# Half of the projection moved between the steps of a recurrence, with reciprocal roots on VectorE

## The edit

Four of the eight projections (groups 0 to 3) no longer wait for the end of the recurrence: their pieces are issued between the steps of groups 4 to 7, on all engines. For that the PSUM banks are shared out anew (a transposed x and the states have one bank each, the products two, the transposed parts one, and a second from group 4 on). Centring moves from GpSimd (and from VectorE for the last pair) to ScalarE. ScalarE's square root, VectorE's reciprocal and the factors between them become a reciprocal root of ten or so VectorE operations, the one that the layer norm's chain already used. The copies of the transposed parts and the high parts are done in halves on ScalarE. The loops over groups are unrolled on every engine. The repeat of the parts of the group before stands ahead of the factors of a group instead of inside them.

```diff
-        HR = sb("HR", [P, NH + TILES * 3])
+        HM, HF, HX = (sb(n, [P, NH]) for n in ("HM", "HF", "HX"))
...
+        def split_bank(j, k):
+            return 0 if j >= GROUPS // 2 and k % 2 else 7
...
+            last = E.scalar_tensor_tensor(dst, w, 1.5, dst, ALU.add, ALU.mult)
+            if done is None:
+                yield from chain.link(last)
+            else:
+                last.then_inc(done, 1)
...
+            modulate_pair(0)
+            clip_u(0)
+            clip_u(1)
+            scale_kv(0)
+            modulate_pair(1)
+            low_parts(0)
+            clip_u(2)
+            clip_u(3)
+            scale_kv(1)
+            low_parts(1)
+            scale_kv(2)
+            modulate_pair(2)
+            low_parts(2)
+            clip_u(4)
+            clip_u(5)
+            scale_kv(3)
+            low_parts(3)
+            modulate(6)
+            modulate(7)
+            scale_kv(4)
+            low_parts(4)
+            clip_u(6)
+            clip_u(7)
+            for j in (5, 6):
+                scale_kv(j)
+                low_parts(j)
+            scale_kv(7)
+            low_parts(7, (0,))
...
+            def centred_u(j):
+                par = j % 2
+                act.wait_ge(ln_ready, j // 2 + 1)
+                act.wait_ge(u_stored, nn(j - 1))
+                for k in range(TILES):
+                    n = slice(TILES * j + k, TILES * j + k + 1)
+                    ins = A.activation(U0[par][:, k, :], X1[:, j * GW + k * D:j * GW + (k + 1) * D], ACT.Identity, scale=LA[:, n], bias=LB[:, n])
+                    if k < TILES - 1:
+                        yield
+                ins.then_inc(u0_done, 1)
+                yield
...
+            def copy_uT(j):
+                A.activation(uT[j % 2][:, 0:UW], ps[:, 4, 0:UW], ACT.Copy)
+                yield
+                A.activation(uT[j % 2][:, UW:GW], ps[:, 4, UW:GW], ACT.Copy).then_inc(uT_copied, 1)
...
+            for i in range(GROUPS):
+                squared = square_heads(i - 5) if i >= 5 else iter(())
+                turned = copy_uT(i - 4) if i >= 4 else iter(())
+                parts = copy_d(i - 6) if i >= 6 else iter(())
+                centre = centred_pair((i - 3) // 2) if i >= 3 and i % 2 else iter(())
+                high = high_parts(i - 5) if i >= 5 else iter(())
+                for s in range(STEPS):
+                    act.wait_ge(rnn_mm, STEPS * i + s + 1)
+                    if s == 0:
+                        act.wait_ge(hT_ready, nn(i - 1))
+                    A.activation(hsT[i % 2][:, s * N:(s + 1) * N], ps[:, i % 2, s * N:(s + 1) * N], ACT.Tanh).then_inc(h_ready, 1)
+                    if s < 4:
+                        some(squared, 1)
+                    if s in (6, 7):
+                        some(turned, 1)
+                    if s in (4, 5, 9, 10, 12, 13):
+                        some(centre, 1)
+                    if s in (8, 11, 14, 15):
+                        some(parts, 2)
+                run(centre)
+                run(parts)
+                run(high)
+            act.wait_ge(w1T_ps, 1)
+            A.activation(w1T[:, :, 0:D], ps[:, 3, :].rearrange("p (c d) -> p c d", c=CHUNKS), ACT.Copy).then_inc(w1T_copied, 1)
+            A.activation(w1T[:, :, D], b1[:, :], ACT.Copy).then_inc(w1T_copied, 1)
+            run(square_heads(3))
+            act.wait_ge(gram_ps, 1)
+            A.activation(W1G[:, 0:D], ps[:, 3, 0:D], ACT.Copy).then_inc(gram_copied, 1)
+            A.activation(W1G[:, D:D + 1], ps[:, 3, D:D + 1], ACT.Copy, scale=2.0).then_inc(gram_copied, 1)
+            A.activation(B1S[:, :], ps[:, 3, D + 1:D + 2], ACT.Copy).then_inc(gram_copied, 1)
+            run(copy_uT(4))
+            run(copy_d(2, (0, 1)))
+            run(high_parts(3))
+            for j in range(4, GROUPS):
+                run(square_heads(j))
+                if j + 1 < GROUPS:
+                    run(copy_uT(j + 1))
+                run(copy_d(j - 2, (2, 3)))
+                if j == 4:
+                    for u in (6, 7):
+                        run(centred_u(u))
+                run(copy_d(j - 1, (0, 1)))
+                if j == 4:
+                    square_u(6)
+                    square_u(7)
+                run(high_parts(j))
+            run(copy_d(GROUPS - 2, (2, 3)))
+            run(copy_d(GROUPS - 1, (0,)))
+            run(copy_d(GROUPS - 1, (2,)))
...
+            def factors(j):
+                par = j % 2
+                dve.wait_ge(sqt_done, TILES * (j + 1))
+                dve.wait_ge(v_ready, j)
+                hs, tot = HS[:, 0:NH], HS[:, NH:]
+                V.reduce_sum(hs, SQT[:, :, :, :].rearrange("p a k (h d) -> p (a k h) d", d=HD), AX.X).then_inc(hs_ready, 1)
+                yield
+                dve.wait_ge(hs_ready, j + 1)
+                yield from hd.link(V.reduce_sum(tot, hs.rearrange("p (a h) -> p a h", h=H), AX.X))
+                yield from hd.link(V.tensor_scalar(tot, tot, 1.0 / (CLIP * BETA_UP) ** 2, 1.0 / BETA_UP ** 2, ALU.mult, ALU.max))
+                yield from hd.link(V.scalar_tensor_tensor(HM[:, :].rearrange("p (a h) -> p a h", h=H), hs.rearrange("p (a h) -> p a h", h=H), 1.0 / CLIP ** 2,
+                                                          tot.unsqueeze(2).broadcast_to([P, 3 * TILES, H]), ALU.mult, ALU.max))
+                yield from rsqrt(V, HF[:, :], HM[:, :], HX[:, :], hs, hd, hr_ready)
+                yield
+                dve.wait_ge(hr_ready, j + 1)
+                f = HF[:, 0:TILES * H].unsqueeze(2).broadcast_to([P, TILES * H, HD])
+                V.tensor_tensor(heads(par, 0), heads(par, 0), f, ALU.mult).then_inc(f_ready, 1)
+                yield
...
+            def weave(first, second, each):
+                for _ in second:
+                    some(first, each)
+                run(first)
+            copy_xT(0)
+            copy_xT(1)
+            states(0)
+            copy_xT(2)
+            add_ada()
+            states(1)
+            copy_xT(3)
+            run(norm_pair(0))
+            states(2)
+            copy_xT(4)
+            run(clip_pair(0))
+            states(3)
+            copy_xT(5)
+            chain = norm_pair(1)
+            some(chain, 24)
+            weave(chain, rows_in(0), 12)
+            states(4)
+            copy_xT(6)
+            run(factors(0))
+            run(rows_in(1))
+            run(clip_pair(1))
+            states(5)
+            copy_xT(7)
+            repeat_parts(0)
+            chain = norm_pair(2)
+            weave(chain, factors(1), 2)
+            weave(chain, rows_in(2), 8)
+            states(6)
+            repeat_parts(1)
+            run(factors(2))
+            run(rows_in(3))
+            run(clip_pair(2))
+            states(7)
+            repeat_parts(2)
+            chain = norm_pair(3)
+            weave(chain, factors(3), 4)
+            run(rows_in(4))
+            repeat_parts(3)
+            chain = clip_pair(3)
+            weave(chain, factors(4), 2)
+            for j in range(5, GROUPS):
+                run(rows_in(j))
+                repeat_parts(j - 1)
+                run(factors(j))
...
+            def products(j, which=range(TILES), width=D):
+                for k in which:
+                    pe.wait_ge(uT_copied, j + 1)
+                    pe.wait_ge(t_done, nn(TILES * j + k - 1))
+                    for c in range(0, 3 * D, width):
+                        ins = mm(ps[:, 5 + k % 2, c:c + width], uT[j % 2][:, k * P:(k + 1) * P], wqkv_sb[:, c:c + width], start=True, stop=True)
+                        if c + width < 3 * D:
+                            yield
+                    ins.then_inc(qkv_ps, 1)
+                    yield
...
+                turns = u_transposes(i - 4) if i >= 4 else iter(())
+                rows = products(i - 4) if i >= 4 else iter(())
+                parts = split_transposes(i - 6) if i >= 6 else iter(())
                 for s in range(STEPS):
                     rnn_step(i, s, par)
-                    if s < TILES and not first:
+                    if s < TILES and i:
                         h_transpose(i - 1, 1 - par, s)
-                    if s in x_at and not last:
-                        x_transpose(i + 1, 1 - par, x_at[s], loads)
+                    if s < TILES and not last:
+                        x_transpose(i + 1, 1 - par, s, (i + 1) // 2 + 1)
+                    if s < TILES and last:
+                        w1_transpose(s)
                     if s in bias_at and not last:
                         bias(1 - par, bias_at[s])
                     if s in product_at and not last:
                         x_product(i + 1, 1 - par, product_at[s])
                     if s in ada_at:
                         ada_piece(ada_at[s])
-                    if last and s in x_at:
-                        w1_transpose(x_at[s])
-            group(0, 0, 1)
-            group(1, 1, 2)
-            with pe.Fori(1, GROUPS // 2 - 1) as i:
-                for u in range(2):
```

(106 more changed lines are left out.)

287 lines of the change are left out of this document (84 added, 203 removed).

## The program it belongs to

```python
def reference(x, cond_1024, Wx, Wh, b, w_q, b_q, w_k, b_k, w_v, b_v, ...):
    # the recurrence: 128 dependent steps
    def step(prev_h, xw_t):
        next_h = jnp.tanh(prev_h @ Wh + xw_t)
        return (next_h, next_h)
    x = x + hs                                   # (32, 128, 128)
    # the block
    ada = cond @ w_ada + b_ada
    xn = layer_norm(logmap0(x))                  # logmap0: arctanh(norm) * x / norm
    xm = expmap0(xn * (1 + sc_msa) + sh_msa)     # expmap0: tanh(norm) * v / norm
    q = _to_heads(plin(xm, w_q, b_q))            # plin: expmap0(logmap0(x) @ w + b)
    k = _to_heads(plin(xm, w_k, b_k))            # _to_heads: norms over each head of 8 numbers
    v = _to_heads(plin(xm, w_v, b_v))
    qt, kt, vt = (logmap0(q), logmap0(k), logmap0(v))
    attn = softmax(qt @ kt / sqrt(8))            # 16 heads
    ...                                          # output projection, gate, second norm, hidden layer
```

## The kernel as it stood

| | |
|---|---|
| time, median of 3 runs | 485.09 us (482.22 to 489.54) |
| the profiled execution | 485.04 us, span 483.0 us |
| busy PE, DVE, ACT, POOL | 298.4, 337.8, 252.9, 140.0 us |
| mean granted TensorE clock | 0.776 |
| the table load ahead of the first exponential of the attention (L857) | starts at 227.74 us |

### Profiler output for the unedited kernel

The page is one execution under the profiler, slowest core; times in us unless marked ns, Lnnn a source line. Parts: engine busy times, 40 slices in busy tenths (PEclk is TensorE's granted clock), DMA queues, the critical chain, the costliest instruction groups (busy, mean ns, idle before and its releaser), DMA issues.

```text
span 483.0 us, 11357 instructions
## 1 busy us (share of the span) xinstructions
PE 298.4 (62%) x4161; PEld 208.4 (43%) x4161; DVE 337.8 (70%) x1140; ACT 252.9 (52%) x568; POOL 140.0 (29%) x132
## 2 busy tenths in 40 slices
PE   4389799875043656645999988631006877888400
PEld 3155455453022344534667756621003655666400
DVE  0025758989989877775356645799988876677884
ACT  1123233220042876776899966747054556656734
POOL 2000354446423666544000000422001136462400
PEclk9577767565755987775799989986557899999855
DMA  4533720000000011101122343300000000000033
GB/s 110 130 89 85 168 62 5 3 1 1 0 0 24 25 26 37 36 24 38 32 72 75 84 113 81 94 2 1 0 1 0 2 0 1 1 1 1 1 87 88
DMA packets 35120, 19.34 MB, mean 40 GB/s; under 512 B 3488, under 2 KB 34240, under 8 KB 35072
## 3 DMA queue, kind: packets, MB, share of 16 engines
q1 hardware_dynamic: 35072, 18.71, 15.1%
HBM read 12.04 MB, written 6.65 MB: 39 GB/s over the span
## 4 chain that ended last, share of the span: by engine, by line
DVE 27%; issue 24%; PE 22%; POOL 9%; ACT 6%; SPq 5%; DMA 5%; POOLq 0%; DVEq 0%; ACTq 0%
PE ps L1744 7%; PE ps L1754 3%; PE ps L1731 2%; PE ps L1569 2%; PE ps L1674 2%; DMA Vb<-v_scratch 2%; ACT X L892 2%; DMA x_st<-in_x_dram 1%; POOL UP L674 1%; DVE R L1330 1%; DVE HS L1180 1%; PE ps L1659 1%; POOL QK L736 1%; POOL QK L741 1%; POOL QK L734 1%
## 5 line engine op out<-in xcount | busy, mean ns | idle before, releaser
L776 ACT ACTIVATE hsT<-ps 128x32 f32<-128x32 f32 x128 | 25.2, 197 | 77.6 <-PE ps L1569 77.6
L857 ACT ACTIVATE Pb<-ps 128x1024 f32<-128x1024 f32 x64 | 61.9, 1022 | 7.0 <-PE ps L1731 6.7
L1659 PE MATMUL ps<-ident,UP 128*128 128x128 f32 x64 | 13.4, 348 | 67.8 <-issue 35.9
L1569 PE MATMUL ps<-hsT,wh_sb 128*32 128x32 f32 x1016 | 40.3, 232 | 6.2 <-ACT hsT L776 3.5
L1682 PE MATMUL ps<-wqkv_sb,uT 128*128 128x384 f32 x64 | 30.1, 607 | 22.4 <-ACT uT L799 22.4
L1659 PEld LDWEIGHTS ps<-ident,UP 128*128 128x128 f32 x64 | 8.9, 174 | 74.0 <-issue 44.8
L726 POOL TENSOR_TENSOR QK<-QK,ada 128x512 f32<-128x512 f32 x8 | 11.8, 1478 | 99.7 <-DVE QK L1315 99.6
L1569 PEld LDWEIGHTS ps<-hsT,wh_sb 128*32 128x32 f32 x1016 | 24.6, 127 | 36.3 <-ACT hsT L776 35.3
L1744 PE MATMUL ps<-Pb,Vb 128*32 128x128 f32 x1024 | 37.2, 289 | 3.7 <-DMA Vb<-v_scratch 3.2
L1209 DVE COPY x_st<-ps 128x512 f32<-128x512 f32 x32 | 22.1, 691 | 24.7 <-PE ps L1744 24.7
L1812 PEld LDWEIGHTS ps<-w_sb,Pb 128*128 128x128 f32 x256 | 31.3, 192 | 6.7 <-issue 6.7
(11 more groups left out here) (260 smaller groups left out, 800.5 us busy)
## 6 DMA issues: line engine op xcount, KB each, us to landing
v_scratch<-Vaug SPq DMA_DIRECT2D x16, 144.0 KB, 2.5
Vb<-v_scratch SPq DMA_DIRECT2D x32, 72.0 KB, 2.1
x_st<-in_x_dram SPq DMA_DIRECT2D x32, 64.0 KB, 2.7
X<-in_x_dram SPq DMA_DIRECT2D x16, 128.0 KB, 3.6
o_scratch<-ob SPq DMA_DIRECT2D x32, 64.0 KB, 2.0
out_dram<-X SPq DMA_DIRECT2D x16, 128.0 KB, 2.5
ada<-ada_scratch SPq DMA_DIRECT2D x4, 384.0 KB, 5.7
U<-o_scratch SPq DMA_DIRECT2D x8, 128.0 KB, 2.8
```

The costliest lines, as they stand in the source:

```text
L776: A.activation(hsT[par][:, s * N:(s + 1) * N], ps[:, par, s * N:(s + 1) * N], ACT.Tanh).then_inc(h_ready, 1)
L857: A.activation(Pb[par][:, 2 * hf:2 * hf + 2, :, :].rearrange("p g j q -> p (g j q)"), ps[:, bank:bank + 2, :].rearrange("p g c -> p (g c)" ...
L1569: ins = mm(ps[c:c + 32, par, s * N:(s + 1) * N], wh_sb[:, c:c + 32], rhs, start=False, stop=s == STEPS - 1, skip_group_check=True)
L1659: ins = turn(ps[:, bank, k * P:(k + 1) * P], UP[par][:, k, 0:D], ident[:, :])
```

## Measured

The kernel now needs 6.0% more time.

The changed kernel takes 513.27 us (median of 4 runs, 510.17 to 516.57) against 485.3 us before: ratio 1.060, 95% interval 1.050 to 1.070. It is slower by 6%. The profiled execution took 516.57 us, the slowest of the four, with a span of 514.6 us.

The account below looks back on a forecast made before the run. The prediction took the recurrence and the projection behind it as what the change acts on: 43 us less behind the last tanh, 25 us more in the recurrence, net 18 us, giving 467 us (450 to 484).

Parts of the forecast that it names:

- The recurrence was to pay 25 us: In the recurrence: added work on VectorE, ScalarE and TensorE, with waits in program order, lengthens it 25 us, to about 130.
- the two terms of the sum, recurrence and stage: Recurrence 25 us longer, projection stage behind the last tanh 43 us shorter; net gain 18 us.
- VectorE was to get 35 us more in the recurrence: In the recurrence: VectorE, already busy 13.43 of 15 us, gets some 35 us more, delaying the next group's transposes and copies.
- About 80 us were to be left behind the last tanh: Projection stage behind the recurrence: summed on VectorE to about 80 us, 43 less than before.
- The forecast's parts: Behind the last tanh, on VectorE: statistics, norm and clip chains with woven factors and rows, three groups, tail about 10 us.
- The repeat ahead of the factors was to wait for GpSimd's low parts, and a late group to take 11.5 us: Projection groups behind the recurrence: the moved repeat waits for GpSimd, putting a late group at 11.5 us against about 10.4.
- The root on VectorE was to be about even: In the projection's factors: saved square-root round trip and 1,353 ns reciprocal offset nine operations of about 0.3 us each.
- The other side was 490 us: Recurrence: in-order waits and GpSimd's long operations stretch four groups by 12 us each; 490 us; slower by over 2% 0.09.

## Looking back

### Why the prediction was wrong

It forecast 467 us (450 to 484), faster; the kernel takes 513.3 against 485.3 us.

**The main cause of the outcome.** The pieces woven between the steps made the recurrence 58 us longer (last tanh at 163.0 us instead of 104.7), and the stage behind it became only 25.5 us shorter (99.5 instead of 125.0 us).

The recurrence runs through queues that serve in program order, and the weaving put work and waits into them. In its last four groups, which grew by 55.5 us, TensorE was busy 34.8 us more and idle 20.7 us more. The woven products were a quarter of the chain of waits there. Neither the work nor the waits stand alone:

- With two thirds of the woven products left out, TensorE was busy 19.4 us less but idle 10.3 us more, waiting for VectorE, and the kernel still took 509.1 us.
- With the producers issued earlier and the same work, the last tanh came at 147.0 us and the kernel took 498.2. Only 7 us of this are idle time of TensorE that went; 10 us are the same matmuls in less time at a higher granted clock. The two were not separated.
- With both, the kernel took 497.8 us, the last tanh came at 142.1, and the chain of waits ran through VectorE. Leaving out some 7 us of root operations there brought the last tanh to 137.2 us, 4.9 earlier (kernel 490.5).

So VectorE's queue sets most of the pace once TensorE's work and waits are taken down. The 137.2 us are still 32.5 more than before the change; no run divides these.

The loss is not the interleaving's alone. With all eight projections put behind the recurrence again, the other parts of the change kept, the kernel still took 504.9 us, 8 less than the changed kernel. The largest part of what is left is that two product banks instead of four make VectorE and TensorE wait for each other: with the repeat put back it took 503.2 us, and with four banks besides 492.1. The banks were shared out to make room for the woven pieces, so of the 28 us the interleaving together with its banks, and some 2 us of the repeat, make about 21 (513.3 to 492.1). Of the other 8 the root on VectorE takes 4 (alone in the kernel before: 488.7 against 484.7 us); the rest is not divided.

**The recurrence was to pay 25 us.** This term failed; it measured 58, and the 33 us more are about two thirds of what the two terms of the sum, recurrence and stage, missed together. The prediction took VectorE's load from a row of the recurrence (13.43 of 15 us busy); in the same row TensorE stood at 14.68 of 15 us, and it was called free in the gaps of a step. A step with woven products took 1.42 or 1.85 us instead of 0.66, and TensorE was busy through all of it. At a granted clock of 1.00, twice the level of those steps, two such steps took 0.84 and 1.06 us in the kernel with earlier producers; the prediction gave the clock no term. It named waits in program order but gave them no price of their own in the 25 us. Of TensorE's 25.3 idle us in the last four groups of the recurrence, 19.6 are three waits: two for clipped rows (11.2 us together) and one for a product's bank (8.4 us), which VectorE was to free only behind a whole norm chain.

**VectorE was to get 35 us more in the recurrence.** In its last four groups it got 26.5 us more (35.3 to 61.7). The size was roughly right, the conclusion too weak: the next group's states stand in the same queue behind the projection's factors and rows. With the earlier producers and a third of the products, the chain of waits from one group's states to a product of the last group ran through VectorE alone, from 104 to 138.7 us.

**About 80 us were to be left behind the last tanh.** It measured 99.5. The forecast's parts, 30 us to the factors of group 4, three groups of 11.5, and a tail of 10, add up to 74.5 and not to 80. The groups (13.3, 12.1, 11.6) and the tail (11.4) were nearly right; the head, from the last tanh to group 4's factors, took 51.1. It had been summed as VectorE's busy time, and that was right: VectorE was busy for 32.2 us of it. What the sum left out is its waits: 5.4 us for GpSimd's squares, ahead of the last states, which are added 11 us late; 8.3 us for ScalarE's squares; and 4.3 us for products of TensorE.

**The repeat ahead of the factors was to wait for GpSimd's low parts, and a late group to take 11.5 us.** The mechanism is there, the size was not the repeat's: with all groups behind the recurrence the period, from one group's factors to the next group's, was 12.65 us, and moving the repeat back took off 0.5. The halved product banks took 1.3 (12.12 to 10.79 with four). The prediction did not price the sharing of PSUM, which the diff shows.

**The root on VectorE was to be about even.** This nearly held: put alone into the kernel before it gave 488.7 against 484.7 us, 0.35 us of a group.

**The other side was 490 us, by waits that stop the recurrence in order and GpSimd's long operations that hold up VectorE's small ones.** The waits were the way it went. The four groups were to stretch by 12 us each and stretched by 13.9; the larger part of the 23 us by which 490 was too low is the stage behind, taken at 80 us there too. GpSimd's part is small: in the four groups three of VectorE's small operations took about 1.06 us instead of 0.17, each beside a running operation of GpSimd, 2.7 us in all.

### What to carry to other kernels

Before work is woven into a serial chain, list what else stands in each engine's queue and which of it the chain waits for: a piece costs its own time plus the time until its producer is done, and the engine with the least slack can set the new length of a group even where it is not the chain's engine. Read the granted clock beside a busy time before an order is credited with a gain: here the same matmuls took 72.0 or 61.9 us. Price PSUM banks like a resource: two banks for four products turn a pipeline into a hand-over between writer and reader, and no busy row shows it, only the reader's wait for the writer in every group. The Trainium skill, on the page Perfetto Trace Analysis (Identifying Performance Opportunities, Optimization Strategy), says that the same gap repeating on the engine that should be saturated can mean too little SBUF or PSUM; these traces agree, with VectorE's waits of 1.34 and 0.72 us in every group with two banks, which were gone with four.

### What the runs showed of the hardware that was not expected

TensorE's busy time was a poor measure of what its work costs. Leaving out two thirds of the woven products lowered it by 19.4 us (72.0 to 52.6 in four groups), the length of these groups by 9.2 us and the kernel's time by 4; part of the 19.4 us is the granted clock, which was 0.74 and 0.83 in groups 4 and 5 instead of 0.60 and 0.55. The Trainium skill, on the page Trainium Kernel Development and Optimization (Performance Expectations), says that matmul busy time is a bad metric for how close a kernel is to its roofline, because matmuls are pipelined; no run here measures the roofline, and what this run shows is another reason, that waits took the place of the work.

In group 5 of the changed kernel TensorE was busy 18.75 of 19.99 us, yet the granted clock was 0.55, so mostly the lower level of 1.2 GHz; before the change the same group had 0.67 at 10.11 of 10.25 us. What the level costs where TensorE sets the step can be read in group 4 of the kernel with earlier producers: two steps took 3.27 us together at a granted 0.50, and two with the same woven pieces 1.90 us at 1.00 (2.4 GHz). No run here shows how to hold the higher level.
